# A graph-attention layer: accumulator banks drained tile by tile, and each block's result added to the output by two transfers of four row tiles

## The chip, the cores and the metric

The kernel runs on one core of a Trainium2 chip. The metric is the device time of one execution in microseconds (us). Five engines work side by side, each with its own instruction stream, and they order themselves by semaphores: TensorE (PE, with its weight loads shown as PEld), VectorE (DVE), ScalarE (ACT), GpSimd (POOL) and SyncE (SP, which here only issues transfers). Transfers that POOL issues run on a DMA queue of their own (q0), those of SP on another (q1).

## The reference

`x` is 8192 x 256 float32 and `adj` is an 8192 x 8192 matrix of 0 and 1.

```python
h = jnp.maximum(_layernorm(x, axis=-1), 0.0)          # node
hw = h @ W
s1 = hw @ a[:F, 0]; s2 = hw @ a[F:, 0]
e = leaky_relu(s1[:, None] + s2[None, :], negative_slope=0.01)
e = jnp.where(adj > 0, e, NEG_INF)
att = softmax(e, axis=1)
out = x + (hw + att @ h)
```

## The kernel before

A first stage computes the nodes `h`, their split into a high and a low part (`node_hi`, `node_lo`), and `x + hw`, which it writes to `out`. The rest, some nine tenths of the time, adds `att @ h` to that in 8 blocks of 1024 rows. Within a block there are 64 steps, one for each 128 neighbours. Each step does this:

- ACT forms the unnormalised weights in PSUM (L443, two halves of 512 columns), DVE masks them by the adjacency into a ring of 8 slots (L712) and sums them (L729);
- ACT copies the masked weights rounded to PE's format into `p_hi` (L465, 4 slots), and POOL subtracts to get the low part into `p_lo` (L330, 4 slots; the function `low`);
- PE multiplies: `high_products` (L927, L929) and `low_product` (L933) add into four PSUM banks, one for each half of the 256 features and each half of the 1024 rows. That is 12 matmuls of 512 columns a step.

The turn from one block to the next has four parts. ACT drains the four banks into the SBUF tensor `acc` (`take_out`, L482). PE transposes `acc` back to row tiles of 128 rows (`turn_out`, L976, two parts of four tiles). ACT scales each tile by its row's denominator back into `acc` (`scale_out`, L491). POOL then adds `acc` to `out` in DRAM by accumulating transfers (`add_out`, L333 to L340), which its instruction stream has behind `low` of step 7 of the next block. While this goes on, PE runs the first three steps of the next block on two banks alone, and repeats them for the other two when the banks are free.

After the last block ACT and DVE write the result into another tensor, `out_tail`, and POOL adds that by two transfers of four tiles (L362). These are not touched by the change.

Before the change `acc` is `[P, KF, IB]`: for each half of the features, 1024 row positions. A bank goes into 512 consecutive elements, and a scaled tile into two runs of 128 elements that are 1024 elements apart.

Each engine's order is written by hand as loops; no scheduler moves anything. The launch (L1077) gives the queue of POOL's transfers a scratch of 8192 bytes (`dynamic_dma_scratch_size=8192`).

Of the kernel before, what the change touches and what calls it, by code (L numbers as in the profile page):

```python
# [5 lines left out]
P = 128  # L6
# [6 lines left out]
ALU = mybir.AluOpType  # L13
# [7 lines left out]
def gat_layer(nc: bass.Bass, x: bass.AP, adj_t: bass.AP, w: bass.AP, a: bass.AP, out: bass.AP):  # L21
# [10 lines left out]
    G = 4  # L32
# [18 lines left out]
    with ExitStack() as ctx:  # L51
# [12 lines left out]
        p_hi = sb("p_hi", [P, HS, IB], F32R)  # L64
        p_lo = sb("p_lo", [P, LS, IB], F32R)
        r_buf = sb("r_buf", [P, 2, IB], F32)
        acc = sb("acc", [P, KF, IB], F32)

        with nc.sbuf_tensor("wx", [P, KF, FD], F32) as wx:
            pass  # L70
# [21 lines left out]
        second_pass = sb("second_pass", [P, 1], I32)  # L92
        psum = ctx.enter_context(nc.psum_tensor("psum", [P, 8, 512], F32))

        ring_f = ring[:, :, :].bitcast(F32)
        xh_dram = nc.dram_tensor("x_plus_hw", [N, F], F32, kind="Internal").ap().rearrange("(t p) f -> p t f", p=P)

# [2 lines left out]

        xh = [ring_f[:, U - XS + s, :].rearrange("p (k f) -> p k f", f=F) for s in range(XS)]
        node = [ring_f[:, 2, :].rearrange("p (k f) -> p k f", f=F), ring_f[:, 3, :].rearrange("p (k f) -> p k f", f=F),
                acc[:, 0, :].rearrange("p (k f) -> p k f", f=F), acc[:, 1, :].rearrange("p (k f) -> p k f", f=F)]
        node_t = [r_buf[:, 0, 0:2 * F], r_buf[:, 0, 2 * F:4 * F]]
        a_row = r_buf[:, 1, 0:2 * F].rearrange("p (s f) -> p s f", s=2)
        products = r_buf[:, 0, :].rearrange("p (n f) -> p n f", f=F)
# [10 lines left out]
        s1_row, top_row = r_buf[:, 0, :], r_buf[:, 1, :]  # L117
        ones_square = p_hi[:, HS - 1, 0:P]
        node_sums = sums_sb[:, 0:F]
        rows = acc[:, :, :].rearrange("p s (t f) -> p (s t) f", f=F)  # L120

        x_loaded = [sem(f"x_loaded{s}") for s in range(XS)]
        xh_stored = [sem(f"xh_stored{s}") for s in range(XS)]
# [68 lines left out]

        def x_tile(t):
            return x_sb[:, bass.ds(t, 1), :].rearrange("p o f -> p (o f)")

        block = ctx.enter_context(nc.Block())

# [97 lines left out]
        @block.gpsimd  # L295
        def _(pool):
            nc.gpsimd.memset(ident[:, :], 0.0).then_inc(ident_ready, 1)
            pool.wait_ge(ident_ready, 1)
            nc.gpsimd.affine_select(out=ident[:, :], in_=ident[:, :], compare_op=ALU.not_equal, fill=1.0, base=0,  # L299
                                    pattern=[[-1, P]], channel_multiplier=1).then_inc(ident_ready, 1)  # L300
            nc.gpsimd.memset(ones[:, :], 1.0).then_inc(ones_ready, 1)
            nc.gpsimd.memset(ones_r[:, :].bitcast(F32), 1.0).then_inc(ones_ready, 1)

            def low_node(g, s):

                pool.wait_ge(hi_ready, g + 1)
                pool.wait_ge(h_used, 2 + (g + 1) * PG)
                nc.gpsimd.tensor_tensor(node_lo[:, bass.ts(g, G), :], node[s],  # L308
                                        node_hi[:, bass.ts(g, G), :].bitcast(F32), ALU.subtract).then_inc(lo_ready, 1)

            with pool.Fori(0, NI - 1) as i:
                for s in range(XS):
                    low_node(i * XS + s, s)
            for s in range(XS - 1):
                low_node((NI - 1) * XS + s, s)

            pool.wait_ge(s2_max_ready, 1)
            nc.gpsimd.partition_all_reduce(s2_max[:, 1:2], s2_max[:, 0:1], P, bass.bass_isa.ReduceOp.max)\
                .then_inc(c_ready, 1)
            low_node(NG - 1, XS - 1)  # L320

            pool.wait_ge(r_turned_ready, 1)
            pool.dma_start(r_dram, r_turned).then_inc(acc_stored, 16)

            def low(step, k, free=True):

                pool.wait_ge(p_hi_ready, step + 1)
                if free:
                    pool.wait_ge(step_done, step - (LS - 1))
                nc.gpsimd.tensor_tensor(p_lo[:, k % LS, :], ring_f[:, k, :], p_hi[:, k % HS, :].bitcast(F32),  # L330
                                        ALU.subtract).then_inc(p_lo_ready, 1)

            def add_out(b):  # L333

                pool.wait_ge(scaled, (b + 1) * TB)
                for kf in range(KF):
                    columns = slice(kf * P, (kf + 1) * P)
                    pool.dma_start(out_t[:, bass.ts(b, TB), columns],  # L338
                                   acc[:, kf, :].rearrange("p (t f) -> p t f", f=P), accum_op=ALU.add)\
                        .then_inc(acc_stored, 16)  # L340

            def block_of_rows(b, first=False):
                for k in range(U):
                    low(b * T + k, k, not first or k >= LS)
                    if k == U - 1 and not first:
                        add_out(b - 1)
                with pool.Fori(1, Q) as q:
                    for k in range(U):
                        low(b * T + q * U + k, k)

            block_of_rows(0, first=True)

            for s in range(XS):
                pool.wait_ge(xh_stored[s], 32 * NI)
            with pool.Fori(1, NB) as b:
                block_of_rows(b)

            for half in range(2):
                tiles = slice(half * TB // 2, (half + 1) * TB // 2)
                pool.wait_ge(scaled, (NB - 1) * TB + (half + 1) * TB // 4)  # L360
                pool.wait_ge(odd_scaled, (half + 1) * TB // 4)
                pool.dma_start(out_t[:, (NB - 1) * TB + tiles.start:(NB - 1) * TB + tiles.stop, :],  # L362
                               out_tail[:, tiles, :], accum_op=ALU.add).then_inc(acc_stored, 16)

            pool.wait_ge(lowest_done, 2)
            nc.gpsimd.partition_all_reduce(too_low[:, 1:2], too_low[:, 0:1], P, bass.bass_isa.ReduceOp.max)\
                .then_inc(too_low_ready, 1)
            pool.wait_ge(acc_stored, 16 * (2 * NB + 1))

            pool.wait_ge(second_pass_ready, 1)  # L370
            with pool.If(pool.value_load(second_pass[0:1, 0:1]) > 0):
                with pool.Fori(0, NB) as b:

                    pool.wait_ge(candidates_done, (b + 1) * (3 * T + 1))

                    nc.gpsimd.tensor_tensor(ident[:, 0:1], ident[:, 0:1], ident[:, 1:2], ALU.add)
                    nc.gpsimd.partition_all_reduce(work2, row_max, P, bass.bass_isa.ReduceOp.max)\
                        .then_inc(row_max_ready, 1)

        @block.scalar  # L380
        def _(act):
# [91 lines left out]
            def take_out(b):  # L473

                for bank in range(NACC):
                    if bank < NACC - 1:
                        act.wait_ge(acc_ready, b * (NACC - 1) + bank + 1)
                    else:
                        act.wait_ge(step_done, (b + 1) * T)
                    if bank == 0:  # L480
                        act.wait_ge(acc_stored, 32 * b + 16)
                    nc.scalar.activation(acc[:, bank // IH, bank % IH * 512:(bank % IH + 1) * 512], psum[:, bank, :],  # L482
                                         ACT.Copy).then_inc(acc_free, 1)

            def scale_out(b, part):

                act.wait_ge(denom_ready, b + 1)
                act.wait_ge(out_turned, 2 * b + part + 1)
                for n in range(TB // 2):
                    it = part * TB // 2 + n  # L490
                    nc.scalar.activation(acc[:, :, it * P:(it + 1) * P],  # L491
                                         psum[:, NACC // 2 + n // 2, n % 2 * F:(n % 2 + 1) * F]
                                         .rearrange("p (k f) -> p k f", f=P),
                                         ACT.Copy, scale=denom[:, 1, it:it + 1]).then_inc(scaled, 1)

            def block_of_rows(b, row, first=False, last=False):
# [39 lines left out]
            act.wait_ge(acc_stored, 32 * (NB - 1) + 16)  # L536
            for n, bank in enumerate((0, 1)):
                act.wait_ge(acc_ready, (NB - 1) * (NACC - 1) + 1 + 2 * n)
                nc.scalar.activation(acc[:, 0, bank * 512:(bank + 1) * 512], psum[:, bank, :], ACT.Copy)\
                    .then_inc(acc_free, 1)  # L540
            act.wait_ge(denom_ready, NB)
            for part in range(2):
                act.wait_ge(out_turned, 2 * (NB - 1) + part + 1)
# [26 lines left out]
        def _(dve):  # L570
# [198 lines left out]
            for n, bank in enumerate((2, 3)):  # L769
                if n == 0:  # L770
                    dve.wait_ge(acc_ready, (NB - 1) * (NACC - 1) + 2)
                else:
                    dve.wait_ge(step_done, NB * T)
                nc.vector.tensor_copy(acc[:, 1, n * 512:(n + 1) * 512], psum[:, bank, :]).then_inc(acc_free, 1)
            dve.wait_ge(p_lo_ready, NB * T)
            for part in range(2):
                dve.wait_ge(out_turned, 2 * (NB - 1) + part + 1)
# [91 lines left out]
        def _(pe):  # L869
# [100 lines left out]
            def turn_out(part, bank):  # L970

                for n in range(TB // 2):
                    it = part * TB // 2 + n
                    for kf in range(KF):
                        at = n % 2 * F + kf * P
                        mm = nc.tensor.transpose(psum[:, bank + n // 2, at:at + P], acc[:, kf, it * P:(it + 1) * P],  # L976
                                                 ident[:, :])
                mm.then_inc(out_turned, 1)

# [104 lines left out]
```

## Time and profile before

| | us |
|---|---|
| median of 3 runs (lowest to highest) | 1607.62 (1605.06 to 1609.7) |
| the profiled execution, its own time | 1606.0 |
| its span in the trace | 1604.3 |
| PE busy | 1527.6 (95%) |
| DVE busy | 1386.4 (86%) |
| ACT busy | 1358.6 (85%) |
| POOL busy | 1291.8 (81%) |
| mean granted TensorE clock | 0.975 of full |

The shares are means over a first stage of some 110 us, eight blocks of about 180 us and an end of some 30 us. An engine's row in a timeline gives the start, the time taken, and in brackets the idle time before it with what ended it; "issue" there means that the engine waited for nothing that the profile can name.

### The profile page before, as it was taken

Reading aid. Unit: us, or ns where it says so; the run is one execution under the profiler, and the core shown is the slowest. Engines: PE = TensorE matmul, PEld = TensorE weight load, DVE = VectorE, ACT = ScalarE, POOL = GpSimd, SP = SyncE. Lnnn points to the kernel's source line nnn. Section 1 sums busy time; section 2 is a strip of 40 time slices with the busy share of each in tenths; the row PEclk is TensorE's granted clock in tenths of the full one; section 3 lists DMA queues with packets and bytes.
Section 4 is the critical chain, followed back from the end, with each engine's and each line's share of the span. In section 5 each row is a group of like instructions: output and inputs, shape, how many; then the busy total and the mean of one; then the engine's idle time right before and its main releaser. Section 6 shows DMA issues by size and latency. Waiting matters only on the chain.

```text
span 1604.3 us, 25625 instructions
## 1 busy us (share of the span) xinstructions
PE 1527.6 (95%) x6801; PEld 1261.8 (79%) x6801; DVE 1386.4 (86%) x1892; ACT 1358.6 (85%) x1768; POOL 1291.8 (81%) x555
## 2 busy tenths in 40 slices
PE   6869999999998999999998999989999999999995
PEld 5758888888886888788886888768888888888884
DVE  8959999799977999699997899779997999889992
ACT  6868888998887898798897888778988989988882
POOL 2449888798877988598886988769887988879883
PEclk9979999999999999899999999999999999999998
DMA  9665555565555555475555555455555755565541
GB/s 322 215 225 209 196 198 185 181 224 194 200 197 149 191 204 188 144 222 196 186 205 144 209 196 197 180 148 209 185 199 172 224 201 184 191 177 208 198 169 27
DMA packets 112092, 306.77 MB, mean 191 GB/s; under 512 B 5280, under 2 KB 45472, under 8 KB 112048
## 3 DMA queue, kind: packets, MB, share of 16 engines
q1 hardware_dynamic: 96400, 297.82, 53.0%
q0 software_dynamic: 15648, 8.42, 4.3%
q8 instruction: 21, 0.34, 0.1%
q14 instruction: 23, 0.19, 0.0%
HBM read 281.02 MB, written 25.20 MB: 191 GB/s over the span
## 4 chain that ended last, share of the span: by engine, by line
PE 48%; issue 21%; ACT 13%; DVE 13%; POOL 2%; DVEq 1%; DMA 1%; ACTq 0%; POOLq 0%; SPq 0%
PE psum L933 14%; PE psum L927 14%; PE psum L929 14%; ACT psum L443 10%; DVE ring L712 9%; PE psum L888 3%; DVE psum L729 2%; ACT p_hi L465 1%; POOL p_lo L330 1%; PE psum L976 1%; PE psum L966 1%; ACT acc L491 1%; DMA ring<-adj_t 1%; DVEq L712 1%; DVE ring L635 1%
## 5 line engine op out<-in xcount | busy, mean ns | idle before, releaser
L330 POOL TENSOR_TENSOR p_lo<-ring,p_hi 128x1024 fp32r<-128x1024 f32 x512 | 1234.8, 2556 | 189.7 <-ACT p_hi L465 189.4
L712 DVE SCALAR_TENSOR_TENSOR ring<-psum,f,ring 128x512 f32<-128x512 f32 x1022 | 720.9, 746 | 138.5 <-ACT psum L443 132.6
L927 PE MATMUL psum<-p_hi,node_hi 128*128 128x512 f32 x2048 | 806.2, 394 | 3.4 <-ACT acc L491 1.9
L929 PE MATMUL psum<-p_hi,node_lo 128*128 128x512 f32 x2048 | 802.6, 392 | 0.0
L443 ACT ACTIVATE psum<-r_buf,neg_f,f 128x512 f32<-128x512 f32 x1022 | 751.5, 766 | 6.1 <-issue 6.0
L465 ACT ACTIVATE p_hi<-ring 128x1024 fp32r<-128x1024 f32 x511 | 541.8, 1060 | 149.6 <-PE psum L933 149.2
L729 DVE TENSOR_TENSOR psum<-psum,ring 128x1024 f32<-128x1024 f32 x504 | 615.5, 1221 | 0.1
L933 PE MATMUL psum<-p_lo,node_hi 128*128 128x512 f32 x2048 | 560.3, 392 | 22.2 <-POOL p_lo L330 22.2
L933 PEld LDWEIGHTS psum<-p_lo,node_hi 128*128 128x128 f32 x2048 | 387.4, 189 | 105.0 <-POOL p_lo L330 24.2
L927 PEld LDWEIGHTS psum<-p_hi,node_hi 128*128 128x128 f32 x2048 | 388.3, 190 | 86.7 <-ACT acc L491 5.0
L929 PEld LDWEIGHTS psum<-p_hi,node_lo 128*128 128x128 f32 x2048 | 388.4, 190 | 80.1
L888 PE MATMUL psum<-wx,r_buf 128*128 128x258 f32 x256 | 63.6, 392 | 5.5 <-DVE ring L635 5.5
L888 PEld LDWEIGHTS psum<-wx,r_buf 128*128 128x128 f32 x256 | 47.3, 195 | 13.8 <-issue 7.5
L491 ACT ACTIVATE acc<-psum,denom 128x256 f32<-128x256 f32 x56 | 22.0, 476 | 26.5 <-PE psum L976 26.5
L308 POOL TENSOR_TENSOR node_lo<-acc,node_hi 128x1024 f32 (+1 forms) x8 | 18.9, 2360 | 28.8 <-DVE ring L635 18.4
L308 POOL TENSOR_TENSOR node_lo<-ring,node_hi 128x1024 f32 (+1 forms) x8 | 18.9, 2365 | 26.7 <-DVE ring L635 26.7
L338 POOL DMA_DIRECT2D out<-acc x14 | 21.9, 1743 | 22.4 <-issue 22.4
L577 DVE BATCH_NORM_STATS2 stats<-x_sb 128x6 f32<-128x256 f32 (+1 forms) x64 | 25.0, 411 | 3.6 <-DMA x_sb<-x 3.5
L966 PEld LDWEIGHTS psum<-ones,sums_sb 128*128 128x128 f32 x128 | 16.6, 209 | 9.1 <-ACT acc L482 9.0
L878 PE MATMUL psum<-ident,ring 128*128 128x128 f32 x64 | 10.8, 301 | 13.4 <-POOL ident L299 13.4
L966 PE MATMUL psum<-ones,sums_sb 128*128 128x2 f32 x128 | 17.1, 264 | 6.1 <-ACT acc L482 5.7
L735 DVE TENSOR_TENSOR lowest<-lowest,psum 128x8 f32<-128x8 f32 x8 | 1.3, 162 | 24.9 <-PE psum L966 24.9
(73 smaller groups left out, 270.8 us busy)
## 6 DMA issues: line engine op xcount, KB each, us to landing
ring<-adj_t SPq DMA_DIRECT2D x256, 1024.0 KB, 4.7
x_sb<-x SPq DMA_DIRECT2D x16, 512.0 KB, 5.7
out<-ring SPq DMA_DIRECT2D x16, 512.0 KB, 3.0
x_plus_hw<-ring SPq DMA_DIRECT2D x16, 512.0 KB, 4.0
out<-acc POOLq DMA_DIRECT2D x14, 512.0 KB, 8.9
r_buf<-r_rows SPq DMA_DIRECT2D x7, 512.0 KB, 5.4
out<-ring POOLq DMA_DIRECT2D x2, 512.0 KB, 5.6
wx<-w SPq DMA_DIRECT2D x1, 256.0 KB, 3.8
```

Of the source, the lines that this page charges most:

```text
L308: nc.gpsimd.tensor_tensor(node_lo[:, bass.ts(g, G), :], node[s], node_hi[:, bass.ts(g, G), :].bitcast(F32), ALU.subtract).then_inc(lo_read ...
L330: nc.gpsimd.tensor_tensor(p_lo[:, k % LS, :], ring_f[:, k, :], p_hi[:, k % HS, :].bitcast(F32), ALU.subtract).then_inc(p_lo_ready, 1)
L443: nc.scalar.activation(psum[:, W0 + half, :], r_buf[:, row, half * 512:(half + 1) * 512], ACT.Relu, bias=neg_f1[:, bass.ts(jt, 1)], scale= ...
L465: nc.scalar.activation(p_hi[:, k % HS, :], ring_f[:, k, :], ACT.Relu).then_inc(p_hi_ready, 1)
L491: nc.scalar.activation(acc[:, :, it * P:(it + 1) * P], psum[:, NACC // 2 + n // 2, n % 2 * F:(n % 2 + 1) * F] .rearrange("p (k f) -> p k f ...
L712: nc.vector.scalar_tensor_tensor(out=ring_f[:, k, columns], in0=psum[:, W0 + half, :], scalar=f1[:, bass.ts(jt, 1)], in1=ring[:, k, column ...
L729: nc.vector.tensor_tensor(sum_psum, sum_psum, ring_f[:, k, :], ALU.add).then_inc(sum_done, 1)
L888: last = nc.tensor.matmul(psum[:, 4 + 2 * pair + k, 0:FD], node_t[pair][:, n * P:(n + 1) * P], wx[:, kf, :], start=(kf == 0), stop=(kf == ...
L927: nc.tensor.matmul(psum[:, bank, :], node_hi[:, jt, features(bank)], p_hi[:, jt % HS, columns(bank)], start=(jt == 0), stop=False)
L929: nc.tensor.matmul(psum[:, bank, :], node_lo[:, jt, features(bank)], p_hi[:, jt % HS, columns(bank)], start=False, stop=False)
L933: return nc.tensor.matmul(psum[:, bank, :], node_hi[:, jt, features(bank)], p_lo[:, jt % LS, columns(bank)], start=False, stop=(jt == T - 1))
L966: mm = nc.tensor.matmul(psum[:, bank, 2 * it:2 * it + 2], sums_sb[:, it * P:(it + 1) * P], ones[:, :], start=True, stop=True)
```

## The change

`acc` becomes `[P, TB, F]`: for each of the 8 row tiles, its 256 features side by side. A drained bank now goes into four runs of 128 elements, one in each of four tiles (`bank_in_acc`), a scaled tile into one run of 256, and the transposes read the same 128 columns through the new layout. `add_out` takes a part: each of its two transfers now moves four whole tiles, 1024 bytes a row, where one moved 512 bytes of a row for all eight tiles. The first stands behind `low` of step 4, the second behind `low` of step 7, and each waits for its own four tiles to be scaled.

```diff
-        acc = sb("acc", [P, KF, IB], F32)
+        acc = sb("acc", [P, TB, F], F32)
...
+        turned_acc = acc[:, :, :].rearrange("p t (k f) -> p t k f", f=P)
...
+        def bank_in_acc(bank):
+            tiles = slice(bank % IH * 4, (bank % IH + 1) * 4)
+            return turned_acc[:, tiles, bank // IH, :]
+
+        def bank_by_tiles(bank):
+            return psum[:, bank, :].rearrange("p (t f) -> p t f", f=P)
...
-            def add_out(b):
-
-                pool.wait_ge(scaled, (b + 1) * TB)
-                for kf in range(KF):
-                    columns = slice(kf * P, (kf + 1) * P)
-                    pool.dma_start(out_t[:, bass.ts(b, TB), columns],
-                                   acc[:, kf, :].rearrange("p (t f) -> p t f", f=P), accum_op=ALU.add)\
-                        .then_inc(acc_stored, 16)
+            def add_out(b, part):
+
+                half = TB // 2
+                pool.wait_ge(scaled, b * TB + (part + 1) * half)
+                pool.dma_start(out_t[:, bass.ds(b * TB + part * half, half), :],
+                               acc[:, part * half:(part + 1) * half, :], accum_op=ALU.add).then_inc(acc_stored, 16)
 
             def block_of_rows(b, first=False):
                 for k in range(U):
                     low(b * T + k, k, not first or k >= LS)
+                    if k == LS and not first:
+                        add_out(b - 1, 0)
                     if k == U - 1 and not first:
-                        add_out(b - 1)
+                        add_out(b - 1, 1)
...
-                    nc.scalar.activation(acc[:, bank // IH, bank % IH * 512:(bank % IH + 1) * 512], psum[:, bank, :],
-                                         ACT.Copy).then_inc(acc_free, 1)
+                    nc.scalar.activation(bank_in_acc(bank), bank_by_tiles(bank), ACT.Copy).then_inc(acc_free, 1)
...
-                    nc.scalar.activation(acc[:, :, it * P:(it + 1) * P],
-                                         psum[:, NACC // 2 + n // 2, n % 2 * F:(n % 2 + 1) * F]
-                                         .rearrange("p (k f) -> p k f", f=P),
+                    nc.scalar.activation(acc[:, it, :], psum[:, NACC // 2 + n // 2, n % 2 * F:(n % 2 + 1) * F],
                                          ACT.Copy, scale=denom[:, 1, it:it + 1]).then_inc(scaled, 1)
...
-                        mm = nc.tensor.transpose(psum[:, bank + n // 2, at:at + P], acc[:, kf, it * P:(it + 1) * P],
+                        mm = nc.tensor.transpose(psum[:, bank + n // 2, at:at + P], turned_acc[:, it, kf, :],
```

On POOL, at the start of a later block, the stream of before has the low parts of steps 4 to 7 (L330) and then both transfers (L338):

```order
L330 TENSOR_TENSOR p_lo<-ring,p_hi 128x1024
L327 REGISTER_ALU
L330 TENSOR_TENSOR p_lo<-ring,p_hi 128x1024
L327 REGISTER_ALU
L330 TENSOR_TENSOR p_lo<-ring,p_hi 128x1024
L327 REGISTER_ALU
L330 TENSOR_TENSOR p_lo<-ring,p_hi 128x1024
L335 REGISTER_ALU
L338 ISA
L338 DMA out<-acc 128x8x128
L338 ISA
L338 DMA out<-acc 128x8x128
```

The same place of the changed kernel, from behind the low part of step 4 on (`low` is at L338, `add_out` at L345):

```order
L344 ISA
L345 ISA
L345 DMA out<-acc 128x4x256
L335 REGISTER_ALU
L338 TENSOR_TENSOR p_lo<-ring,p_hi 128x1024
L335 REGISTER_ALU
L338 TENSOR_TENSOR p_lo<-ring,p_hi 128x1024
L335 REGISTER_ALU
L338 TENSOR_TENSOR p_lo<-ring,p_hi 128x1024
L344 REGISTER_ALU
L345 ISA
L345 DMA out<-acc 128x4x256
```

The first transfer has moved ahead of the low parts of steps 5, 6 and 7; the second stands where both stood; each names half as many pieces, of twice the length.

On ACT the turn of before drains four banks (L482) and scales two parts of four tiles (L491):

```order
L482 ACTIVATE acc<-psum 128x512
L477 REGISTER_ALU
L482 ACTIVATE acc<-psum 128x512
L477 REGISTER_ALU
L482 ACTIVATE acc<-psum 128x512 x2
L442 REGISTER_ALU
L443 ACTIVATE psum<-r_buf,neg_f,f 128x512 x2
L465 ACTIVATE p_hi<-ring 128x1024
L488 ISA
L491 ACTIVATE acc<-psum,denom 128x2x128 x4
```

The changed kernel has there, with `take_out` at L490, the weights at L451, the high part at L473 and `scale_out` at L498:

```order
L490 ACTIVATE acc<-psum 128x4x128
L485 REGISTER_ALU
L490 ACTIVATE acc<-psum 128x4x128
L485 REGISTER_ALU
L490 ACTIVATE acc<-psum 128x4x128 x2
L450 REGISTER_ALU
L451 ACTIVATE psum<-r_buf,neg_f,f 128x512 x2
L473 ACTIVATE p_hi<-ring 128x1024
L495 ISA
L498 ACTIVATE acc<-psum,denom 128x256 x4
```

Nothing moves on ACT; a drain is written as four runs of 128, and a scaled tile as one run of 256.

## Rows read from the trace of the kernel before

**Rows 1.** The page: busy us of each engine, share of the span, instructions.

```profile
PE 1527.6 (95%) x6801; PEld 1261.8 (79%) x6801; DVE 1386.4 (86%) x1892; ACT 1358.6 (85%) x1768; POOL 1291.8 (81%) x555
```

**Rows 2.** Waits, all engines: waiter, releaser: us in total, times, longest.

```profile
PE psum L933 <- POOL p_lo L330: 22.2, 4, 5.6
POOL out L338 <- issue: 22.4, 3, 7.5
```

**Rows 3.** Timeline of POOL, turn to block 2: start, us, instructions [idle before, releaser].

```profile
493.15 1.53 POOL L338 DMA_DIRECT2D out<-acc  x1
502.21 1.57 POOL L338 DMA_DIRECT2D out<-acc  x1 [7.53 <-issue]
```

**Rows 4.** Timeline of PE there: the low products of four steps.

```profile
497.71 1.07 PE L933 MATMUL psum<-p_lo,node_hi 128*128 128x512 f32 x4
...
506.19 2.07 PE L933 MATMUL psum<-p_lo,node_hi 128*128 128x512 f32 x4 [5.59 <-POOL p_lo L330]
...
511.41 1.10 PE L933 MATMUL psum<-p_lo,node_hi 128*128 128x512 f32 x4
...
514.15 1.07 PE L933 MATMUL psum<-p_lo,node_hi 128*128 128x512 f32 x4
```

**Rows 5.** Window of 10 us: busy (x) PE, PEld, DVE, ACT, POOL; clock; DMA; GB/s.

```profile
500.00:510.00 10.00, 4.41 (x12) 3.21 (x11) 4.04 (x5) 3.14 (x5) 7.79 (x4) 0.72 0.70 81
```

**Rows 6.** DMA in 493 to 502.2, then 1587 to 1593.7: KB, us to landing.

```profile
out<-acc POOLq DMA_DIRECT2D x1, 512.0 KB, 8.8
...
out<-ring POOLq DMA_DIRECT2D x1, 512.0 KB, 5.7
```

**Rows 7.** Timeline of POOL: transfers of blocks 1, 5, 6, 7 and the end.

```profile
312.87 3.21 POOL L338 DMA_DIRECT2D out<-acc  x2
...
1057.52 1.55 POOL L338 DMA_DIRECT2D out<-acc  x1
...
1244.27 3.16 POOL L338 DMA_DIRECT2D out<-acc  x2
...
1424.62 3.12 POOL L338 DMA_DIRECT2D out<-acc  x2
...
1587.84 1.30 POOL L362 DMA_DIRECT2D out<-ring  x1 [12.53 <-DVE ring L780]
...
1593.70 1.28 POOL L362 DMA_DIRECT2D out<-ring  x1 [4.56 <-issue]
```

**Rows 8.** Timeline of DVE in the same turn to block 2.

```profile
501.50 1.40 DVE L712 SCALAR_TENSOR_TENSOR ring<-psum,f,ring 128x512 f32<-128x512 f32 x2
502.82 1.22 DVE L729 TENSOR_TENSOR psum<-psum,ring 128x1024 f32<-128x1024 f32 x1
```

**Rows 9.** Turn to block 1: timeline of POOL, then of PE.

```profile
303.40 9.52 POOL L330 TENSOR_TENSOR p_lo<-ring,p_hi 128x1024 fp32r<-128x1024 f32 x4 [6.21 <-ACT p_hi L465]
...
314.81 3.71 POOL L330 TENSOR_TENSOR p_lo<-ring,p_hi 128x1024 fp32r<-128x1024 f32 x1
...
311.98 1.07 PE L933 MATMUL psum<-p_lo,node_hi 128*128 128x512 f32 x4
...
320.13 1.07 PE L933 MATMUL psum<-p_lo,node_hi 128*128 128x512 f32 x4
```

**Rows 10.** Timeline of PE, block 5: low products ahead of the wait and behind it.

```profile
1062.08 1.07 PE L933 MATMUL psum<-p_lo,node_hi 128*128 128x512 f32 x4
...
1077.93 1.07 PE L933 MATMUL psum<-p_lo,node_hi 128*128 128x512 f32 x4
```

**Rows 11.** Lines L338 and L362: duration ns min/median/max, first and last start.

```profile
L338 POOL DMA_DIRECT2D out<-acc x14: 1515/1562/2242, 312.9 to 1425.5; - x14
L362 POOL DMA_DIRECT2D out<-ring x2: 1282/1292/1303, 1587.8 to 1593.7; - x2
```

**Rows 12.** Lines L491 and L546: duration ns min/median/max, first and last start.

```profile
L491 ACT ACTIVATE acc<-psum,denom x56: 465/476/486, 296.1 to 1411.7; 128x256 f32<-128x256 f32 x56
L546 ACT ACTIVATE ring<-psum,denom x4: 466/470/474, 1586.4 to 1587.6; 128x256 f32<-128x256 f32 x4
```

More of the change, by code:

```diff
@@ L102, in gat_layer @@
         node = [ring_f[:, 2, :].rearrange("p (k f) -> p k f", f=F), ring_f[:, 3, :].rearrange("p (k f) -> p k f", f=F),
-                acc[:, 0, :].rearrange("p (k f) -> p k f", f=F), acc[:, 1, :].rearrange("p (k f) -> p k f", f=F)]
+                acc[:, 0:G, :], acc[:, G:2 * G, :]]
         node_t = [r_buf[:, 0, 0:2 * F], r_buf[:, 0, 2 * F:4 * F]]
@@ L119, in gat_layer @@
         node_sums = sums_sb[:, 0:F]
-        rows = acc[:, :, :].rearrange("p s (t f) -> p (s t) f", f=F)
+        rows = acc[:, :, :]
         x_loaded = [sem(f"x_loaded{s}") for s in range(XS)]
@@ L538, in _ @@
                 act.wait_ge(acc_ready, (NB - 1) * (NACC - 1) + 1 + 2 * n)
-                nc.scalar.activation(acc[:, 0, bank * 512:(bank + 1) * 512], psum[:, bank, :], ACT.Copy)\
-                    .then_inc(acc_free, 1)
+                nc.scalar.activation(bank_in_acc(bank), bank_by_tiles(bank), ACT.Copy).then_inc(acc_free, 1)
             act.wait_ge(denom_ready, NB)
@@ L773, in _ @@
                     dve.wait_ge(step_done, NB * T)
-                nc.vector.tensor_copy(acc[:, 1, n * 512:(n + 1) * 512], psum[:, bank, :]).then_inc(acc_free, 1)
+                nc.vector.tensor_copy(bank_in_acc(bank), bank_by_tiles(bank)).then_inc(acc_free, 1)
             dve.wait_ge(p_lo_ready, NB * T)
```

## The prediction

> **What bounds the kernel now.** I read the page first. PE is busy for 1527.6 of the 1604.3 us [rows 1]: in the blocks nearly everything that holds PE up is lost for good. In a steady stretch its low products follow each other every 2.72 us, as the two PE rows of the turn to block 1 show, (320.13 - 311.98) / 3 [rows 9]. POOL is the next to look at, since each low product needs a low part from it.
>
> Then I read who waits for whom. PE waits for POOL's low parts 22.2 us in all, in 4 waits of at most 5.6. POOL itself stands still ahead of a transfer of `add_out` 3 times, 22.4 us in all, for nothing that the profile can name [rows 2].
>
> The timelines join the two. In the turn to block 2 the first transfer is issued at 493.15 and the second only at 502.21, after 7.53 idle [rows 3]. All low parts behind it are late, and PE stands for 5.59 us before 506.19 [rows 4]. Blocks 4 and 5 show the same picture. The fourth wait of PE is none of these: only three of the seven turns have one, and in blocks 1, 3, 6 and 7 the two transfers go out together, as in block 1 (x2) [rows 7].
>
> What does POOL wait for? In block 2 the first transfer lands 8.8 us after its issue, at 501.95; the second starts 0.26 later. At the end the second transfer of `out_tail` also stands, 4.56 us: the first lands 5.7 us after 1587.84, at 1593.54, and the second starts at 1593.70 [rows 3, 6, 7]. So where there is a wait, it ends when the transfer ahead has landed.
>
> Why only sometimes? Counting the accumulating transfers from 1, the second of each pair stands at the 4th, 8th, 10th and, at the end, the 16th, and not at the 2nd, 6th, 12th and 14th. My estimate from this pattern is two stores of limited room, each emptied when the next transfer would not fit, which waits for all that is in flight. One holds three transfers of 1024 pieces but not four, and would run over at the 4th, 7th, 10th and 13th. The other holds seven but not eight, and would run over at the 8th and, with the two transfers of half as many pieces, at the 16th. An overflow at an odd number costs nothing, since nothing is in flight there. This gives all eight even cases, but no row shows the stores.
>
> **The change part by part.**
>
> *The price of one wait.* From the low product before it to the second one after it there are three steps, 3 x 2.72 = 8.15 us when nothing stands. In block 2 they take 514.15 - 497.71 = 16.44, so 8.29 us are lost [rows 4]; in block 5, 1077.93 - 1062.08 = 15.85, so 7.70 [rows 10]. This is more than PE's idle 5.6 because PE starts again slowly: in the window from 500 to 510 the granted clock is 0.72, between its two levels 1.2 and 2.4 GHz, after the idle [rows 5]. With block 4 like block 5 the three waits cost 8.29 + 7.70 + 7.70 = 23.7 us. A check by periods: from the transfers of block 5 to those of block 6, with one wait, it is 186.75 us, and from there to block 7, without one, 180.35 [rows 7]. That makes 6.4 a wait, 19.2 for three; the two turns are not quite equal, so I keep the direct price as the value and this as the low end.
>
> *Fewer pieces.* Half as many per transfer. By the estimate the small store would then run over first at about the 8th transfer, in block 4, and again at the 15th, which has nothing in flight; the large one at the 16th. Of the three waits one stays due, the second transfer of block 4; the one at the end stays.
>
> *Apart.* The second transfer is now issued behind three more low parts. Four take 9.52 us, 2.38 each [rows 9]; the issue of a transfer of the new shape takes 1.29, as at the end (L362), against 1.56 [rows 11]. So it comes 1.29 + 7.14 = 8.4 us behind the first. The first lands between 5.7 us (new shape, no other traffic) and 8.8 us (old shape, beside the adjacency loads) after its issue [rows 6]. Even then POOL would stand some 0.4 to 0.7 us, and in only one block, or in all seven if the estimate is wrong.
>
> *Is there room for that, and for the first issue ahead of three low parts?* In the turn to block 1 the low part of step 5 ends at 303.40 + 2 x 2.38 = 308.2; with a transfer ahead of it, at 309.5. PE wants it at 311.98: 2.5 us to spare. ACT cannot be late for it, as POOL's four run without idle there. Steps 6 and 7 gain another 0.3 each. The low part of step 8, behind both transfers, ends at 303.40 + 5 x 2.38 + 2 x 1.29 = 317.9, against 314.81 + 3.71 = 318.5 now; PE wants it at 320.13 [rows 9]. What is added is hidden behind PE's own steps, with over 2 us of cover; beyond that, each microsecond would be lost in full. The wait for four scaled tiles holds nothing: ACT scales all eight before the high part that step 4's low part needs.
>
> The Trainium skill has a rule against this reading (SBUF — State Buffer, section SBUF: two separate sides): while DVE runs an operation in its two-port mode, GpSimd is locked out of the shared ports and cannot write the descriptors of its transfers. By that the waits would stay, and the time with them. The trace disagrees: POOL goes on at 502.21 in the middle of a DVE stretch that runs from 501.50 to 504.04 [rows 3, 8], and it stands 4.56 us at the end of the kernel too, after DVE's last scaling had released the first transfer [rows 7].
>
> *Drains and scaling.* A drain is written in four runs instead of one, a scaled tile in one instead of two. The rows have one pair of this kind: 256 columns in two runs take 476 ns, in one run 470 [rows 12], 6 ns a run. A drain costs 3 x 6 = 18 ns more, 28 of them on ACT 0.5 us if all is on the path; 56 scaled tiles give back 0.3. From below it is nothing; from above, if a run cost ten times that, 28 x 0.18 = 5 us. I take 0.2, near the rows. The drains at the end by DVE and the transposes read and write the same bytes, at no price I can find.
>
> **The sum.** 1606.0 (the profiled execution, of which the span is 1604.3) - 23.7 + 0.2 = 1582.5. That execution lies 1.6 under the median of the runs; on the median it is 1584.
>
> **The rivals.**
>
> *One wait of three stays.* The estimate leaves one due in block 4, and if the first transfer lands later than I think, by over 2 us, PE stands there again. Against it: 8.8 us is the old shape's landing. 1584 + 7.7 = 1592.
>
> *DVE's work holds the second transfer, not the one ahead.* For it: the profile names no releaser, and DVE is at work through most of the 7.53 us. Against it: POOL goes on while DVE still runs [rows 3, 8], and both landings fit within 0.3 us. Then three waits remain, at the second transfers or elsewhere: 1607. This is what the Trainium skill's rule above would make of it.
>
> *The end's wait goes too*, if the room is larger than I read: 4.56 us on the path, 1584 - 4.6 = 1579.
>
> *The first transfer stands as well, in every block.* The place is POOL between the low parts of steps 4 and 5, where three low parts are queued behind it. If it is held as the second was, 7.5 us, step 5's low part ends at 308.2 + 1.3 + 7.5 = 317.0 for a product due at 311.98. PE stands 5.0 us, which costs about 7 with the slow restart, seven times 49: 1584 + 49 = 1633. It decides from 2.5 us a block on. Against it: none of the seven first transfers stood before; for it, only that they move to another place.
>
> **How the numbers follow.** My forecast has 0.80, one wait left 0.07, all left 0.05, the end's wait gone too 0.05, slower 0.03. The time is that of the first, 1584. Its own range is 1580 to 1589: the low price of the waits (19.2) adds 4.5 above, and the slow restarts, unequal by 0.6 between two blocks, leave some us below. The whole range reaches to the neighbours, 1578 to 1592. About 0.3% (4.8 us) is what a measurement can tell from no change: faster 0.92, same 0.05, slower 0.03.
>
> **What would show it.** Right, if POOL's waits ahead of `out<-acc` are gone or under 1 us, PE's waits for `p_lo` shrink from 22.2 us to about 5.6 (the one that is not from a transfer), the turns of blocks 2, 4 and 5 have PE's low products 2.72 apart, and the second transfer of `out_tail` still stands some 4.5 us. Wrong, if a second transfer stands although the first has landed, if a first transfer stands, or if a drain grows by more than 0.1 us.

## The result, and the profile after

| | before | after |
|---|---|---|
| median, measured side by side (4 runs each), us | 1606.34 (1604.1 to 1609.7) | 1586.62 (1584.43 to 1588.24) |
| ratio | | 0.9875, interval 0.9851 to 0.9898 |
| the profiled execution, its own time | 1606.0 | 1585.49 |
| its span | 1604.3 | 1583.7 |
| mean granted TensorE clock | 0.975 | 0.982 |

The change gains 19.7 us, 1.25%, and the interval excludes 1. 23.5 were predicted; the median of 1586.62 lies within the predicted range of 1580 to 1589, 2.6 above its value of 1584. In the new numbering `low` is L338, `add_out` L345, the drains L490, the scaling L498, the low products L937, and the transfers of `out_tail` L370.

The page and the waits of the changed kernel (waiter, releaser: us in total, times, longest) answer to [rows 1, 2]. "..." marks lines left out, here and below:

```profile
PE 1520.6 (96%) x6801; PEld 1256.5 (79%) x6801; DVE 1386.9 (88%) x1892; ACT 1358.3 (86%) x1768; POOL 1289.4 (81%) x555
...
PE psum L937 <- POOL p_lo L338: 5.5, 1, 5.5
POOL out L370 <- issue: 4.6, 1, 4.6
```

The line `POOL out <- issue` with its 22.4 us is gone for the block transfers, and PE's four waits for low parts have become one, the one that never belonged to a transfer. The wait of the second `out_tail` transfer stays.

The turn to block 2, POOL and then PE's low products, answers to [rows 3, 4]:

```profile
485.36 1.29 POOL L345 DMA_DIRECT2D out<-acc  x1
486.17 7.62 POOL L338 TENSOR_TENSOR p_lo<-ring,p_hi 128x1024 fp32r<-128x1024 f32 x3
493.25 1.79 POOL L345 DMA_DIRECT2D out<-acc  x1
494.06 12.89 POOL L338 TENSOR_TENSOR p_lo<-ring,p_hi 128x1024 fp32r<-128x1024 f32 x5
```

```profile
497.05 1.07 PE L937 MATMUL psum<-p_lo,node_hi 128*128 128x512 f32 x4
...
499.77 1.07 PE L937 MATMUL psum<-p_lo,node_hi 128*128 128x512 f32 x4
...
502.49 1.07 PE L937 MATMUL psum<-p_lo,node_hi 128*128 128x512 f32 x4
...
505.21 1.07 PE L937 MATMUL psum<-p_lo,node_hi 128*128 128x512 f32 x4
```

These are the same four steps as in [rows 4]: of the low products of this block that have four matmuls, the 5th to the 8th. No row has a bracket: nothing stood. Three steps take 505.21 - 497.05 = 8.16 us where they took 16.44 [rows 4], 8.28 less. The windows from 490 to 510 (columns as in [rows 5]) show PE busy throughout at the full granted clock, 2.4 GHz, where the kernel before had 0.72 from 500 to 510:

```profile
490.00:500.00 10.00, 10.00 (x46) 8.26 (x45) 10.00 (x13) 10.00 (x14) 10.00 (x6) 1.00 0.85 238
500.00:510.00 10.00, 10.00 (x46) 8.28 (x45) 10.00 (x13) 9.04 (x12) 10.00 (x5) 1.00 0.77 242
```

**Where the span went.** PE's transposes at the turns (name, count: duration ns min/median/max, first and last start) cut the span of the two profiled executions in three: what lies ahead of the first turn, the stretch of the turns, and the end. Before, then after:

```profile
L976 PE MATMUL psum<-ident,acc x128: 270/273/421, 295.1 to 1586.9; 128*128 128x128 f32 x128
```

```profile
L980 PE MATMUL psum<-ident,acc x128: 271/273/421, 294.0 to 1563.5; 128*128 128x128 f32 x128
```

The stretch of the turns shrank from 1291.8 to 1269.5, by 22.3 us. Up to the first turn it is 1.1 less. But the end grew: from the last transpose to the end of the span it took 1604.3 - 1586.9 = 17.4 and now takes 1583.7 - 1563.5 = 20.2, 2.8 more. Together -22.3 - 1.1 + 2.8 = -20.6, the difference of the spans. The end's growth was not in the prediction. It lies in one instruction, PE's branch over the second pass, before and after (PEldq is PE's sequencer; columns as above):

```profile
L1025 PEldq COMPARE_BRANCH  x1: 462/462/462, 1603.4 to 1603.4; - x1
```

```profile
L1029 PEldq COMPARE_BRANCH  x1: 3324/3324/3324, 1580.1 to 1580.1; - x1
```

### The profile page after: what moved, and what is told of

Its sections match the earlier page's. It is cut to its first block, busy times and chain, and to the rows that moved or that the text cites. A ratio compares the mean times of both kernels' runs of the same rounds, so it can differ in the third digit from the quotient of the medians.

```text
span 1583.7 us, 25632 instructions
## 1 busy us (share of the span) xinstructions
PE 1520.6 (96%) x6801; PEld 1256.5 (79%) x6801; DVE 1386.9 (88%) x1892; ACT 1358.3 (86%) x1768; POOL 1289.4 (81%) x555
## 4 chain that ended last, share of the span: by engine, by line
PE 49%; issue 18%; ACT 15%; DVE 15%; DVEq 1%; ACTq 1%; POOL 0%; DMA 0%; SPq 0%; POOLq 0%
PE psum L931 15%; PE psum L937 15%; PE psum L933 15%; ACT psum L451 11%; DVE ring L716 10%; PE psum L892 3%; DVE psum L733 2%; ACT p_hi L473 2%; PE psum L970 1%; PE psum L980 1%; ACT acc L498 1%; DVE ring L639 1%; DVEq L716 1%; DVE stats L581 1%; ACT acc L490 1%
## 5 line engine op out<-in xcount | busy, mean ns | idle before, releaser
L338 POOL TENSOR_TENSOR p_lo<-ring,p_hi 128x1024 fp32r<-128x1024 f32 x512 | 1239.5, 2569 | 191.7 <-ACT p_hi L473 191.6
L451 ACT ACTIVATE psum<-r_buf,neg_f,f 128x512 f32<-128x512 f32 x1022 | 751.6, 766 | 6.2 <-issue 6.1
L473 ACT ACTIVATE p_hi<-ring 128x1024 fp32r<-128x1024 f32 x511 | 541.9, 1061 | 125.3 <-PE psum L937 124.5
L937 PE MATMUL psum<-p_lo,node_hi 128*128 128x512 f32 x2048 | 557.6, 391 | 5.5 <-POOL p_lo L338 5.5
L937 PEld LDWEIGHTS psum<-p_lo,node_hi 128*128 128x128 f32 x2048 | 385.8, 188 | 86.6 <-POOL p_lo L338 6.1
L498 ACT ACTIVATE acc<-psum,denom 128x256 f32<-128x256 f32 x56 | 21.9, 475 | 27.7 <-PE psum L980 27.7
L980 PEld LDWEIGHTS psum<-ident,acc 128*128 128x128 f32 x128 | 16.9, 158 | 7.3 <-ACT acc L498 4.4
```

What stands on the lines that cost most here:

```text
L451: nc.scalar.activation(psum[:, W0 + half, :], r_buf[:, row, half * 512:(half + 1) * 512], ACT.Relu, bias=neg_f1[:, bass.ts(jt, 1)], scale= ...
L473: nc.scalar.activation(p_hi[:, k % HS, :], ring_f[:, k, :], ACT.Relu).then_inc(p_hi_ready, 1)
L937: return nc.tensor.matmul(psum[:, bank, :], node_hi[:, jt, features(bank)], p_lo[:, jt % LS, columns(bank)], start=False, stop=(jt == T - 1))
```

## The experiments

Two questions: is it the room for POOL's transfers that makes the waits, and which part of the change takes them away; and does the longer end belong to the change?

**The parts of the change one by one.** The changed kernel with both transfers behind `low` of step 7 (the new pieces, not apart):

```diff
-                    if k == LS and not first:
-                        add_out(b - 1, 0)
                     if k == U - 1 and not first:
+                        add_out(b - 1, 0)
                         add_out(b - 1, 1)
```

> The changed kernel with both transfers of a block behind the low part of step 7, as before: the new layout and the halved pieces alone. Room theory (two stores of limited room, filled by the pieces of the transfers): one wait in the blocks, at the 8th transfer (block 4), and the one at the end; POOL stands there until the first has landed, 4 to 6.5 us, and PE loses 4 to 7; 1589 to 1594 us. Rival, distance alone: the second transfer of a pair stands because the first is still in flight, whatever its pieces; three waits or more stay, 1604 us or more. Rival, pieces alone and completely: no wait in the blocks, 1587.

Measured: 1593.32 us, ratio 0.9928 (0.9906 to 0.995). The waits, and POOL's timeline at the only one in a block:

```profile
PE psum L936 <- POOL p_lo L338: 11.0, 2, 5.8
POOL out L345 <- issue: 7.6, 1, 7.6
POOL out L369 <- issue: 4.7, 1, 4.7
```

```profile
856.37 1.27 POOL L345 DMA_DIRECT2D out<-acc  x1
865.22 1.29 POOL L345 DMA_DIRECT2D out<-acc  x1 [7.58 <-issue]
```

One wait of three is left, at the 8th transfer, in block 4, which is where the estimate of two stores put it; blocks 2 and 5, with the same transfers, have none. So fewer pieces remove two waits of three: the stretch of the turns is 1571.2 - 292.8 = 1278.4 us, 13.4 less than before.

The kernel before with its old layout and its old 1024 pieces, only three low parts apart:

```diff
-            def add_out(b):
+            def add_out(b, part):
...
-                for kf in range(KF):
+                for kf in (part,):
...
+                    if k == LS and not first:
+                        add_out(b - 1, 0)
                     if k == U - 1 and not first:
-                        add_out(b - 1)
+                        add_out(b - 1, 1)
```

> The kernel before with its two transfers (old layout, 1024 pieces of 512 bytes) three low parts apart, the first behind the low part of step 4. Room theory: the second is still held at the 4th, 8th and 10th transfer until the first has landed, but that is now at most 0.5 us of POOL (the first lands 8.8 us after its issue, the second comes some 8.7 behind it); PE waits for no low part in the blocks; 1606.3 - 23.5 = 1583, up to 1586 if the end is as long as in the changed kernel. Rival, pieces: waits of over 2 us stay in three blocks, 1600 or more.

Measured: 1588.65 us, ratio 0.9891 (0.9868 to 0.9914), not to be told from the change as a whole. No wait ahead of a block transfer is listed, and the two lines of interest read as in the changed kernel:

```profile
PE psum L935 <- POOL p_lo L330: 5.7, 1, 5.7
POOL out L364 <- issue: 4.6, 1, 4.6
```

In block 2 the second transfer starts 8.05 us behind the first, which landed 6.3 us after its issue:

```profile
485.26 1.55 POOL L338 DMA_DIRECT2D out<-acc  x1
486.21 7.76 POOL L330 TENSOR_TENSOR p_lo<-ring,p_hi 128x1024 fp32r<-128x1024 f32 x3
493.31 2.20 POOL L338 DMA_DIRECT2D out<-acc  x1
```

So the distance alone removes all three: the first has landed when the second would have to wait for it. The time is 2.7 above the expected range. The stretch of the turns shrank to 1565.2 - 293.9 = 1271.3, by 20.5 us where 23.5 were put, and the end has the long branch again, 3.68 us.

The new layout alone, with `acc` as `[P, TB, F]` but the two transfers by halves of the features, both behind step 7:

```diff
-                    pool.dma_start(out_t[:, bass.ts(b, TB), columns],
-                                   acc[:, kf, :].rearrange("p (t f) -> p t f", f=P), accum_op=ALU.add)\
+                    pool.dma_start(out_t[:, bass.ts(b, TB), columns], acc[:, :, columns], accum_op=ALU.add)\
```

> The changed layout of acc (drains in four runs, scaled tiles in one) with the old transfers: each one half of the features of all eight tiles, 1024 pieces of 512 bytes, both behind the low part of step 7. Both theories: the three waits at the 4th, 8th and 10th transfer stay as before; the layout costs or gives less than 1 us; 1604 to 1608. If the new layout itself were worth something, or cost something, it would show here as a drain (583 ns) or a scaled tile (476 ns) changed by over 20 ns.

Measured: 1609.11 us, ratio 1.0013 (1.0002 to 1.0023). The three waits are all there:

```profile
POOL out L346 <- issue: 22.5, 3, 7.6
PE psum L936 <- POOL p_lo L338: 22.4, 4, 5.7
```

The layout by itself gains nothing. The time is 1.1 above the expected range, and the interval just excludes 1: some 2 us slower. Its stretch of the turns, 293.9 to 1585.3, is 1291.4 us, as in the kernel before, so the new layout loses nothing there; where the 2 us lie in the medians stays open. In this one profile the branch at the end took 3.86 us.

**The room.** The kernel before, with one number changed in its launch:

```diff
-    nc = bacc.Bacc("TRN2", target_bir_lowering=False, num_devices=1, dynamic_dma_scratch_size=8192)
+    nc = bacc.Bacc("TRN2", target_bir_lowering=False, num_devices=1, dynamic_dma_scratch_size=8704)
```

> The kernel before with nothing changed but the scratch of POOL's transfers, 8704 bytes instead of 8192. Room theory: the two stores that hold three and seven transfers at 8192 bytes are just short of four and eight; an entry of 15.8 to 18 bytes fits both (65 entries of a DMA engine a transfer in the one, 129 in the other). At 16 bytes there are 543 usable: overflow at the 5th, 9th and 13th transfer, all of them first ones with nothing in flight, none at the 16th. So no wait at all, at the end neither: 1606.3 - 23.5 - 4.6 = 1578 us. Rival, DVE's work or anything else holds the second transfer: the waits stay where they are, 1606.

Measured: 1582.84 us, ratio 0.9862 (0.9844 to 0.988), where 1578 was expected; the profiled execution, whose branch at the end was short, took 1579.42. No wait on "issue" ahead of any transfer is left, the end's included; POOL issues both transfers of block 2 in one go, and the only wait for a low part is the one that was always there:

```profile
PE psum L933 <- POOL p_lo L330: 5.8, 1, 5.8
```

```profile
489.64 3.10 POOL L338 DMA_DIRECT2D out<-acc  x2
```

This does with 512 bytes all that the change does, and takes the wait at the end too. It rules out that DVE's work held the transfers, since DVE does just what it did. But more room could have helped in some other way than the one that I estimated, so the next two made it smaller:

```diff
-    nc = bacc.Bacc("TRN2", target_bir_lowering=False, num_devices=1, dynamic_dma_scratch_size=8192)
+    nc = bacc.Bacc("TRN2", target_bir_lowering=False, num_devices=1, dynamic_dma_scratch_size=6144)
```

> The kernel before, with the room for descriptors of GpSimd's transfers at 6144 instead of 8192. Theory of two stores (now fixed by the runs so far: per transfer 65 entries of one and 129 of the other at 1024 pieces, 33 and 65 at 512, 5 for the small ones of the first pass; room for scratch/16 - 1; an overflow waits for all in flight): only the 6th accumulating transfer (block 3) and the 16th (the end) run over with one in flight, so one wait of 7.6 us in the blocks instead of three, in a block that had none, and the end's of 4.6; PE's waits for p_lo from 22.2 to about 11; the time is 1606.8 - 2 x 7.9 = 1591. Rival, that less room only means more waits: four or more waits, 1607 to 1620. Rival, that 8704 won by something other than those waits: the same three places, 1607.

Measured: 1595.94 us in one execution, below every run of the same kernel with 8192 (1603.12 is the lowest). There is one wait in the blocks, in block 3, which had none before, and the end's:

```profile
677.56 1.53 POOL L338 DMA_DIRECT2D out<-acc  x1
686.56 1.57 POOL L338 DMA_DIRECT2D out<-acc  x1 [7.47 <-issue]
```

The first landed 8.8 us after 677.56, at 686.36, 0.2 ahead of the second's start. The place is that of the estimate, and "less room, more waits" falls: what counts is whether the overflow falls on the second of a pair. The time was to be 1591 and is 5 more. The two waits saved gave 12.2 us in the stretch of the turns (1291.8 to 1279.6) rather than 15.8, and the branch at the end, of which more below, was long, 2.9 more than in the first profile of before. A start shorter by 0.9, and a base (1606.8) 0.8 above that profile, take the rest back.

With 4096 in the same place:

> The kernel before, with the room at 4096. Theory of two stores: one holds fewer than two transfers, so the second of every pair waits for the first: a wait of about 7.5 us in all seven blocks and the end's; PE's waits for p_lo about 7 x 5.6 = 39 us and more; 1606.8 + 4 x 7.7 = 1637. Rival, that the number of waits doesn't hang on the room: three waits, 1607.

Measured: 1640.03 us in one execution, 32 slower than the kernel before beside it (1607.92) and 3 more than expected. Every second transfer stands:

```profile
POOL out L338 <- issue: 52.8, 7, 7.8
...
PE psum L933 <- POOL p_lo L330: 45.0, 8, 6.0
```

The changed kernel with 8704:

> The changed kernel, with the room at 8704 instead of 8192. No block wait is left to take; by the theory the 16th transfer, the second of out_tail, no longer runs over, so POOL's 4.6 us at the end go and nothing else: 1586.6 - 4.6 = 1582, the same as the kernel before with this room (1582.8). Rival, that the end's wait is hidden behind PE's last branch, which takes 3.3 us in the changed kernel and 0.46 in the kernel before: then 1584 to 1585, as the end is set by the branch.

Measured: 1583.72 us, ratio 0.9844 (0.9822 to 0.9865). The end's two transfers go out together, where the second stood for 4.56 us:

```profile
1567.23 2.61 POOL L370 DMA_DIRECT2D out<-ring  x2 [12.53 <-DVE ring L784]
```

From its last transpose, at 1566.3, to the end of the span, 1582.5, it is 16.2 us where the change alone has 20.2. In the medians the gain is 2.9, by the ratios to before 5.0; the intervals overlap. With this room the changed kernel and the kernel before (0.9862) can't be told apart: the change has nothing left to do.

**The end.** The changed kernel with 8704 and 16 more transposes, on PE behind its last `turn_out`:

```diff
             turn_out(1, S0)
+            for n in range(16):
+                nc.tensor.transpose(psum[:, 0, n % 4 * P:(n % 4 + 1) * P], ident[:, :], ident[:, :])
```

> As e7, with 16 more transposes on PE behind its last turn_out, ahead of the branch over the second pass; their results are read by nobody. They move the place of PE's last instructions against the 16 KB packets in which its instructions are fetched. Theory: in the changed kernel PE's last branch takes 3.3 us since the fetch for what lies behind it starts only at the branch; with 16 more instructions ahead the fetch falls before it, and the branch takes 0.46 us as in the kernel before; the end comes up to 2.9 us earlier than in e7: 1579 to 1580. Rival: the branch costs 3.3 us wherever it lies, or is not on the path: as e7 or up to 1 us later.

Measured: 1582.84 us, ratio 0.9839 (0.982 to 0.9858): by the times the same as without them, where 1579 to 1580 was expected. By the trace the branch is short, and from the last transpose of `turn_out` (1567.0) to the end (1581.1) it is 14.1 us, 2.1 less than 16.2:

```profile
L1031 PEldq COMPARE_BRANCH  x1: 457/457/457, 1579.6 to 1579.6; - x1
```

That looked like proof that the place of the code decides. But the kernel before with 6144 and with 4096 has the very instructions of the kernel before, and its branches took 3324 and 3049 ns, against 462. So three kernels were profiled once more, word for word:

> The kernel before, word for word, profiled once more. PE's last branch (over the second pass) took 0.46 us in two profiles of its code (as it was, and with the room at 8704) and 3.0 to 3.3 us in two others (room at 6144 and 4096). Theory a: it is a matter of the single execution, when PE's instructions happened to be fetched: then this profile may show either, and a branch of about 3.3 us would prove it, with a fetch after the branch's start. Theory b: it belongs to the program as built: 0.46 us again, with a fetch some 18 us ahead of the end. Three waits ahead of the block transfers and about 1607 us by both.

> The kernel before with the room at 6144, word for word as e5, profiled once more. Theory a: the last branch may be short this time; theory b: 3.3 us again. One block wait, in block 3, by both; 1593 to 1596.

> The changed kernel, word for word, profiled once more. Theory a: the last branch may be short this time; theory b: 3.3 us again. No block wait and the end's 4.6 us by both; about 1586.

Their branches, in that order (1606.92, 1593.73 and 1586.46 us):

```profile
L1025 PEldq COMPARE_BRANCH  x1: 3524/3524/3524, 1601.3 to 1601.3; - x1
```

```profile
L1025 PEldq COMPARE_BRANCH  x1: 458/458/458, 1591.1 to 1591.1; - x1
```

```profile
L1029 PEldq COMPARE_BRANCH  x1: 3924/3924/3924, 1580.4 to 1580.4; - x1
```

The kernel before is long this time, and the one with 6144 is short. It is a matter of the single execution. The queues of instructions show what differs. In the 26 us that end where the branch begins, the first profile of before has a packet on q8, PE's, and the second has none:

```profile
q0 software_dynamic: 1056, 1.05, 28.6%
q8 instruction: 1, 0.02, 0.2%
```

```profile
q0 software_dynamic: 1056, 1.05, 30.8%
```

In all fourteen profiles it is so: where a fetch fell between 13 and 18 us ahead of the branch (before, e4, e8, e10, e12) it took 0.46 us, and where none did, a fetch began 0.7 to 1.5 us behind its start and it took 3.0 to 3.9. The Trainium skill has a rule for this (Runtime: NRT & Kernel Launch, section Instruction fetch mechanics): a branch that is taken, to a place outside the two blocks of instructions at hand, has to wait for that block. The rows agree; why the block is at hand in some executions of the same code only, they don't show.

The change alone with the 16 transposes:

> The changed kernel with the 16 transposes of e8 behind PE's last turn_out, the room left at 8192. If the number of PE's instructions decides whether the fetch falls before the branch, the last branch takes 0.46 us here as in e8, and the time is 1584 to 1586 (up to 2.9 us less than the changed kernel, less what the transposes take); if it is chance, it may take 3.3 us, and the time is 1586 to 1588. POOL's 4.6 us at the end stay by both.

Measured: 1585.2 us, ratio 0.9863 (0.9847 to 0.988), not to be told from 0.9875. The branch took 0.46 us again, and from the last transpose of `turn_out` (1565.0) to the end (1582.7) it is 17.7 us where the change alone had 20.2:

```profile
L1031 PEldq COMPARE_BRANCH  x1: 457/457/457, 1581.8 to 1581.8; - x1
```

With the transposes the branch was short twice out of two; in the six profiles of the change and its parts without them (two of the change, e1, e2, e3, e7) it was long. The code of before came out short three times and long three times. Whether the transposes decide it or it fell so stays open.

## Why the prediction was right, and where it missed

**What the waits are** held. They end when the transfer ahead has landed (block 3 in e5: 0.2 us behind), and they come and go with the room. The estimate of two stores named the places in e1, e5 and e6 ahead of those runs. With numbers it reads so: a transfer of 1024 pieces takes 65 entries of one store and 129 of the other (1024 over the 16 DMA engines is 64, twice that 128, and one more each), one of 512 pieces 33 and 65, and a store has as many entries as the room has units of 16 bytes: 256, 384, 512, 544. Counting up to the first that doesn't fit, then from zero again, gives every wait seen at an even number and no other; with 544 entries all overflows fall on odd numbers, where nothing is in flight. It is an estimate that fits all places; no row shows a store. The 65 and the 33 have a counterpart in the packets: in block 2 one transfer of before has 1040 packets on q0, 65 for each of the 16 engines, and one of the changed kernel 528, 33 for each (windows 493 to 502.2 and 485 to 493; the share behind the bytes is of the window):

```profile
q0 software_dynamic: 1040, 0.52, 46.3%
```

```profile
q0 software_dynamic: 528, 0.52, 46.5%
```

The unit of 16 bytes agrees with the Trainium skill (DMA: Bandwidth & Descriptors, section Terms), where a descriptor is 16 bytes and those of POOL's transfers are written to rings in SBUF.

**The rival that DVE's work holds the second transfer** is out by e4, which leaves the work and its order as they are and loses the waits. The prediction's own evidence at 502.21 was weak: the row at 501.50 merges two instructions of 0.75 us, and the second begins at about 502.15, so POOL goes on at the seam of two, not clearly within one [rows 8]. The stand at the end, with DVE idle from 1588.4 on, was the better sign.

**The price of the waits** was a little too high: 23.7 for three. The local price in block 2 held (8.28 against 8.29). But the stretch of the turns is 1291.8 and 1290.8 us in the two profiles of before, 1269.5 and 1268.7 in those of the change: 22.2 us. Over all the runs a wait costs between 6.8 (three, against the mean 1270.8 of the seven profiles without one) and 8.1 (one); seven cost 7.5 each. The gap lies mostly in block 4. From one turn's first transpose to the next one's, blocks 2, 4 and 5 took 194.0, 190.4 and 187.4 us before and 185.6, 184.1 and 180.3 after: 8.4, 6.3 and 7.1 us for their waits, and 8.0, 5.5 and 7.5 in the second profiles. The price beside the wait was as assumed in block 4 too: three steps take 886.79 - 870.97 = 15.82 us, 7.67 lost. But some of it comes back at the turn that ends the block, where PE stands for about 3 us in both kernels: behind that stand the changed kernel was granted less of the clock. Before, then after (the sums of the weights, the first transposes, and a window of 5 us from 0.2 us behind the start of the sums, clock third from the end):

```profile
1034.82 1.95 PE L966 MATMUL psum<-ones,sums_sb 128*128 128x2 f32 x16 [2.79 <-ACT acc L482]
...
1039.06 1.68 PE L976 MATMUL psum<-ident,acc 128*128 128x128 f32 x8
```

```profile
1035.00:1040.00 5.00, 5.00 (x27) 4.36 (x27) 2.90 (x6) 2.60 (x4) 3.15 (x2) 0.70 0.49 197
```

```profile
1017.40 2.92 PE L970 MATMUL psum<-ones,sums_sb 128*128 128x2 f32 x16 [2.90 <-ACT acc L490]
...
1022.88 1.91 PE L980 MATMUL psum<-ident,acc 128*128 128x128 f32 x8
```

```profile
1017.60:1022.60 5.00, 5.00 (x22) 4.52 (x22) 2.21 (x6) 2.58 (x4) 3.16 (x2) 0.56 0.50 197
```

From the sums to the transposes it is 4.24 us before and 5.48 after, 1.2 of the 1.4 us that block 4 lacks, and 4.23 and 5.25 in the second profiles, 1.0 of 2.2. Why the clock fell further here, no run shows.

**Fewer pieces and apart**: each of the two steps came as worked out, one wait left by the first alone, none by the second. The prediction did not say that the second alone suffices, as e2 shows.

**The issue of a transfer of the new shape** was right for the first of each pair and too short for the second. It was to take 1.29 us instead of 1.56. The line of `add_out` answers to [rows 11]:

```profile
L345 POOL DMA_DIRECT2D out<-acc x14: 1273/1596/1852, 304.7 to 1401.9; - x14
```

Its median of 1.60 mixes two places: the seven first transfers take 1.27 to 1.40 us, the seven second ones 1.79 to 1.85. At the same two places the old shape of e2 takes 1.55 to 1.66 and 2.19 to 2.22. So half the pieces save some 0.3 to 0.4 us of POOL's time at either place; why the second one takes longer in both shapes, no row shows. It cost nothing, since POOL's steps there have cover. The two transfers of block 2 started 493.25 - 485.36 = 7.9 us apart, not 8.4, since a low part starts under the issue ahead of it, and an issue under the last low part. The first landed after 5.8 us there, so 2.1 were to spare where I feared a stand of up to 0.7; in block 4, where the estimate has the overflow, it is 5.9 and 7.9.

**Drains and scaling** cost nothing that can be seen. A drain was to take 18 ns more and a scaled tile 6 ns less. The mean drain is 583 ns, and its median 582 in both kernels; a scaled tile takes 475, where it was 476 [rows 12]:

```profile
L498 ACT ACTIVATE acc<-psum,denom 128x256 f32<-128x256 f32 x56 | 21.9, 475 | 27.7 <-PE psum L980 27.7
L490 ACT ACTIVATE acc<-psum 128x512 f32<-128x512 f32 x28 | 14.7, 583 | 0.1
```

**The sum** came to 1582.5 for a profiled execution, which took 1585.49: 3.0 too low. The end is 2.8 of that, a step that was missing. The waits gave 22.3 in the stretch of the turns instead of 23.5, and 1.1 less ahead of the first turn, which nobody forecast, made up for it: that the rest of the sum came out so close is partly luck. The prediction took the end as it stood in the one profile of before, and that was an execution with a short branch. Of the rivals only "the end's wait gone too" was close in time, and it did not happen; e7 shows what it is worth, 4.0 us by the trace (20.2 to 16.2), where 4.56 was put.

## What to carry to other kernels

When an engine that issues transfers stands ahead of some of them for nothing that the profile names, number the transfers and look where the waits fall: a pattern that is not that of the loop points to a room that fills up. Then try the size of that room first, both ways; here one number was worth as much as a new layout, and a smaller room was faster than the given one, because the overflow fell where nothing was in flight. And where two profiles differ by some us at one instruction that the change does not touch, take a second profile of the same kernel before giving it a cause.

## What the runs showed of the hardware

With 8192 bytes and less, some of POOL's accumulating transfers waited until the one issued just ahead of them had landed, 7.4 to 7.8 us in the blocks and 4.6 to 4.8 at the end. With 8704 bytes none did, and with 8 us between the two none in the blocks. The issue of 512 pieces took 1.29 us where that of 1024 took 1.56, and 1.80 against 2.20 at another place. And PE's last branch took 0.46 us or 3.0 to 3.9, in one kernel both (462 and 3524 ns), by whether a fetch on its queue fell 13 to 18 us ahead of it or only behind its start; the step from the last transpose to the end is 17.4 or 20.6 us in two profiles of the kernel before.
